# Pair interactions of a recommendation tower on Trainium2: twelve of 32 product slots per tile turned, their sums by 32-column weights of ones

### What does this kernel compute?

```python
p = emb_inputs[:, ROW_IDX]
q = emb_inputs[:, COL_IDX]
z = jnp.einsum('bne,hne,bnh->bn', p, kernel, q)
h = jnp.concatenate([z, dense_ctx], axis=1)
h = jnp.maximum(h @ W_top1 + b_top1, 0.0)
h = jnp.maximum(h @ W_top2 + b_top2, 0.0)
y = h @ W_top3
```

### What was edited?

Twelve of the 32 slots of a tile are **turned**: the four slots that pair group 0 with each of the groups 1, 2 and 3. In a turned slot K is the weight (64 rows, 128 columns: two pairs of 64) and eT moves (128 samples), eight matmuls of 128 columns (new L500). T then has the pairs' 64 elements on partitions, two pairs at a time, and the samples along the columns. DVE multiplies it with eT of group h, one block repeated eight times (new L392), into `prod_t`, a ring of 6. The sum over 64 elements is now one over partitions, which PE does: a weight of 32 columns holds ones in the upper half of the rows in one column and in the lower half in the next, zeros elsewhere. For each slot four matmuls of 256 columns go to the four 32-partition parts of psZ (new L524). Two turned slots form a **burst** of eight such matmuls, three steps after the second of them.

The other 20 slots (**upright**) are all reduced by DVE and ACT, 7 pairs on DVE and 9 on ACT (5 and 7 in "second"). `prod_b`, `EVERY` and the chunks go. z has 640 columns instead of 512: three blocks of upright ones (304 pairs, 16 dense, 64 zeros) and two blocks from psZ (192 pairs, 64 zeros), so the first layer has five blocks. eT is doubled. Steps of the transposes, of z and of the layers move, and the slots of a group are interleaved by `ORDER`.

```diff
-EVERY = 4
-CHUNKS = {4: range(0, 16), 8: range(16, 32), 12: range(32, 48), 16: range(48, 64)}
-LAST_CHUNKS = {3: range(0, 64)}
+TURNED_RING = 6
+BURST = 2
+SUM_LAG = 3
+QUAD = 32
+ORDER = ("first second",
+         "turned turned first turned second turned",
+         "cross turned first turned cross turned cross turned second cross",
+         "cross turned cross cross turned first cross cross turned cross cross turned second cross")
-TR_STEP = (-4, 2, 10, 20)
-Z_STEP = 6
-MLP_STEP = {("l1", 0): (1, 17), ("l1", 1): (1, 21), ("l1", 2): (1, 24), ("l1", 3): (1, 29),
-            ("l2", 0): (2, 16), ("l2", 1): (2, 21), ("l3", 0): (2, 25)}
-BEFORE_LAST_STEP = MLP_STEP | {("l2", 0): (2, 0), ("l2", 1): (2, 4), ("l3", 0): (2, 8)}
+TR_STEP = (-4, -1, 4, 15)
+TR_STEP_0 = (-1, 1, 4, 15)
+Z_STEP = 8
+MLP_STEP = {("l1", 0): (1, 11), ("l1", 1): (1, 18), ("l1", 2): (1, 21), ("l1", 3): (1, 25),
+            ("l2", 0): (2, 11), ("l2", 1): (2, 18), ("l3", 0): (2, 22)}
+BEFORE_LAST_STEP = MLP_STEP | {("l2", 0): (2, 1), ("l2", 1): (2, 6), ("l3", 0): (2, 11)}
...
-            return {16: 7 if s % 8 == 2 else 8, 12: 5}[SIZE[s]]
+            return {16: 7, 12: 5}[SIZE[s]]
...
             def multiply(t, s):
+                if kind == "turned":
+                    if s == first_turned[h]:
+                        dve.wait_ge(bank_free, ordinal["tr", t, h] + 1)
+                    n = turned_at[t, s] - TURNED_RING
+                    if n >= 0:
+                        dve.wait_ge(summed, n // BURST + 1)
+                    j = (GF * h) // 2 + a
+                    nc.vector.tensor_tensor(place_turned(t, s).rearrange("p (q b) -> p q b", b=P),
+                                            T[:, s_ring(t, s), :].rearrange("p (q b) -> p q b", b=P),
+                                            eT[:, u, j:j + 1, :].broadcast_to([P, 2 * GS, P]), ALU.mult).then_inc(mult_done, 1)
+                    return
...
             def products(t, s):
+                if kind == "turned":
+                    for m in range(GS):
+                        for x in (0, 1):
+                            rows = slice(x * D, x * D + D)
+                            last = nc.tensor.matmul(T[:, s_ring(t, s), x * BANK + m * P:x * BANK + (m + 1) * P],
+                                                    kst[rows, at + m * P:at + (m + 1) * P], eT[rows, t % 2, GS * g + m, :],
+                                                    start=True, stop=True)
+                    last.then_inc(t_ready, 1)
+                    return
...
-            def sum_chunk(n, hs):
-                for h in hs:
-                    last = nc.tensor.matmul(psZ[:, 0:P], prod_b[:, n % 2, :, h], ident[:, :], is_transpose=True,
-                                            start=(h == 0), stop=(h == D - 1))
+            def sum_burst(t, n):
+                pe.wait_ge(mult_done, NS * t + TURNED[BURST * n + BURST - 1] + 1)
+                for k in range(BURST * n, BURST * n + BURST):
+                    p = place_turned(t, TURNED[k])
+                    for c in range(P // QUAD):
+                        last = nc.tensor.matmul(psZ[c * QUAD:(c + 1) * QUAD, 0:2 * P], ones[:, QUAD - 2 - 2 * k:2 * QUAD - 2 - 2 * k],
+                                                p[:, 2 * c * P:(2 * c + 2) * P], start=(k == 0), stop=(k == len(TURNED) - 1))
+                last.then_inc(summed, 1)
...
```

More of the change, by code:

```diff
@@ L43, in plan @@
     for h in range(fields // GF):
[L44 to L47, removed]
         f = [GF * h + x for x in range(GF)]
[L49 to L53, removed]
+        cross = [(g, a) for g in CROSS_BLOCKS.get(h, ()) for a in range(GS)]
+        turned = [(g, a) for g in TURNED_BLOCKS.get(h, ()) for a in range(GS)]
+        for kind in ORDER[h].split():
+            if kind == "cross":
+                g, a = cross.pop(0)
+                slots.append(((kind, g, h, a), [[(GF * g + 2 * a + x, j) for j in f] for x in (0, 1)]))
+            elif kind == "turned":
+                g, a = turned.pop(0)
+                slots.append(((kind, g, h, a), [[(GF * g + 2 * m + x, j) for m in range(GS) for j in f[2 * a:2 * a + 2]]
+                                                for x in (0, 1)]))
+            elif kind == "first":
+                slots.append(((kind, h, h, None),
+                              [[(f[x], j) for j in f[2:8]] + [(f[4 + x], j) for j in f[6:8]] for x in (0, 1)]))
+            else:
+                slots.append(((kind, h, h, None),
+                              [[(f[2], j) for j in f[4:8]] + [(f[0], f[1]), (f[4], f[5])],
+                               [(f[3], j) for j in f[4:8]] + [(f[3], f[2]), (f[7], f[6])]]))
+        assert not cross and not turned
     return slots
@@ L65, in runs, with z_columns @@
     return out
[L68 to L79, removed]
+def z_columns(slots, dense):
+    at, k, columns = 0, 0, []
+    upright = sum(len(halves[0]) + len(halves[1]) for (kind, *_), halves in slots if kind != "turned")
+    blocks = -(-(upright + dense) // P)
+    for (kind, *_), halves in slots:
+        n = len(halves[0]) + len(halves[1])
+        if kind != "turned":
+            columns.append(list(range(at, at + n)))
+            at += n
+        else:
+            columns.append([blocks * P + q % 2 * P + q // 2 * QUAD + 2 * k + j for q in range(n // 2) for j in (0, 1)])
+            k += 1
+    return columns, upright, (blocks + 2) * P
 def dlrm_tower(nc, dense, ids, tables, W1, b1, W2, b2, W3, KT, out):
@@ L95, in dlrm_tower @@
     K_AT = [sum(SIZE[:s]) for s in range(NS)]
[L96 to L99, removed]
+    UPRIGHT = [s for s in range(NS) if SLOTS[s][0][0] != "turned"]
+    TURNED = [s for s in range(NS) if SLOTS[s][0][0] == "turned"]
+    Z_COLUMNS, DENSE_AT, z_rows = z_columns(SLOTS, DC)
+    Z_AT = {s: Z_COLUMNS[s][0] for s in UPRIGHT}
+    ZB = KC - 2
+    assert z_rows == KC * P and len(TURNED) <= QUAD // 2 and len(TURNED) % BURST == 0
+    assert sum(SIZE) == NP and 2 * D == P and TILES % 2 == 0
     STEPS = TILES * NS
@@ L120, in dlrm_tower @@
         for g in range(GROUPS):
-            uses.append((max(-1, NS * t + TR_STEP[g]), "tr", t, g))
+            uses.append((NS * t + (TR_STEP if t else TR_STEP_0)[g], "tr", t, g))
         if t < TILES - 1:
@@ L450, in products @@
                     pe.wait_ge(bank_free, ordinal["tr", t, g] + 1)
-                if kind != "cross":
+                if kind in ("first", "second"):
                     pe.wait_ge(bank_free, ordinal["tr", t, h] + 1)
```

118 lines of the change are left out of this document (62 added, 56 removed).

### Where does the old version spend its time?

How to read it: one execution, slowest core, us unless ns; L and a number is a source line. 1 busy time by engine, 2 the same in 40 slices (tenths; PEclk the granted TensorE clock), 3 DMA queues, 4 the chain that set the end, 5 groups by cost and what they waited for, 6 DMA issues and landing times.

```text
span 914.5 us, 17660 instructions
## 1 busy us (share of the span) xinstructions
PE 824.4 (90%) x4484; PEld 501.1 (55%) x4484; DVE 790.7 (86%) x1024; ACT 811.7 (89%) x6304; POOL 488.1 (53%) x526
## 2 busy tenths in 40 slices
PE   2779899998999989999898999989999898999998
PEld 1336355564655636465564755646555564655657
DVE  1899999789989899889989899978999789988793
ACT  0899999889998999989999899988999889998895
POOL 7777765455555555555555556555555455553000
PEclk9899999999999999999999999989999999999999
DMA  4741111011111111111111111100111011110000
GB/s 117 245 147 28 27 26 21 18 21 21 22 21 19 21 20 23 19 20 22 22 20 21 21 20 21 21 20 17 21 22 20 18 22 20 22 22 15 1 2 1
DMA packets 26983, 28.04 MB, mean 31 GB/s; under 512 B 13561, under 2 KB 14594, under 8 KB 26882
## 3 DMA queue, kind: packets, MB, share of 16 engines
q0 software_dynamic: 16384, 16.81, 9.6%
q1 hardware_dynamic: 10498, 10.11, 3.5%
HBM read 26.87 MB, written 0.01 MB: 29 GB/s over the span
## 4 chain that ended last, share of the span: by engine, by line
PE 54%; ACT 20%; DVE 17%; issue 6%; POOL 2%; DMA 0%; DVEq 0%; POOLq 0%
PE T L462 27%; ACT prod L317 18%; PE psZ L472 18%; DVE prod L376 9%; PE psE L420 6%; DVE z L389 4%; DVE prod_b L376 4%; PE psE L407 2%; POOL E L260 2%; ACT eT L292 1%; PE psE L415 1%; PE T L420 1%; ACT h1T L299 0%; ACT zT L309 0%; DMA E<-tbl,idx 0%
## 5 line engine op out<-in xcount | busy, mean ns | idle before, releaser
L317 ACT ACTIVATE prod<-prod 128x64 f32<-128x64 f32 x3072 | 737.6, 245 | 14.8 <-DVE prod L376 13.0
L260 POOL DMA_INDIRECT E<-tbl,idx x512 | 483.0, 943 | 351.4 <-DVE prod L376 172.8
L317 ACT ACTIVATION_READ_ACCUMULATOR prod<-prod 128x1 f32 x3072 | 585.3, 191 | 0.0
L462 PE MATMUL T<-kst,eT 64*128 64x512 f32 (+5 forms) x2688 | 521.6, 511 | 30.2 <-DVE prod L376 16.8
L376 DVE TENSOR_TENSOR prod<-T,E 128x1024 f32<-128x1024 f32 x288 | 346.6, 1218 | 70.9 <-PE T L462 66.3
L462 PEld LDWEIGHTS T<-kst,eT 64*128 64x128 f32 x2688 | 236.9, 188 | 224.7 <-issue 141.6
L389 DVE TENSOR_REDUCE z<-prod 128x8 f32<-128x512 f32 (+2 forms) x384 | 242.7, 632 | 0.0
L472 PEld LDWEIGHTS psZ<-ident,prod_b 128*128 128x128 f32 x1024 | 155.1, 258 | 34.8 <-issue 33.0
L472 PE MATMUL psZ<-ident,prod_b 128*128 128x128 f32 x1024 | 166.3, 316 | 0.0
L376 DVE TENSOR_TENSOR prod_b<-T,E 128x1024 f32<-128x1024 f32 x96 | 116.6, 1215 | 0.0
L420 PE MATMUL psE<-zT,w 128*128 128x256 f32 (+1 forms) x256 | 65.5, 402 | 27.0 <-ACT eT L292 26.3
(11 more groups left out here) (26 smaller groups left out, 93.3 us busy)
## 6 DMA issues: line engine op xcount, KB each, us to landing
E<-tbl,idx POOLq DMA_INDIRECT x512, 2.4
kst<-K_T SPq DMA_DIRECT2D x28, 256.0 KB, 5.2
w<-W_top SPq DMA_DIRECT2D x1, 1024.0 KB
kst<-K_T SPq DMA_DIRECT2D x4, 192.0 KB, 5.8
w<-W_top SPq DMA_DIRECT2D x1, 512.0 KB
z<-dense_ctx SPq DMA_DIRECT2D x16, 8.0 KB, 1.6
idx<-ids SPq DMA_DIRECT2D x1, 240.0 KB, 6.2
y_out_dram<-y SPq DMA_DIRECT2D x7, 1.0 KB
```

Of the source, the lines that this page charges most:

```text
L260: nc.gpsimd.indirect_dma_start(out=E[:, u, f, :], out_offset=None, in_=tables[f], in_offset=bass.IndirectOffsetOnAxis(ap=idx[:, t, f:f + 1 ...
L317: last = nc.scalar.activation(x, x, ACT.Copy, accum_out=z[:, t % 2, Z_AT[s] + m:Z_AT[s] + m + 1])
L462: last = nc.tensor.matmul(T[:, s_ring(t, s), x * BANK + m * D:x * BANK + (m + w) * D], eT[rows, i // 2, :], kst[rows, at + m * D:at + (m + ...
```

### How long did it take before?

| | |
|---|---|
| time, median of 3 runs | 914.67 us (913.3 to 919.67) |
| the profiled execution's own time | 916.32 us |
| its span | 914.5 us |
| PE busy | 824.4 us (90%) |
| ACT busy | 811.7 us (89%) |
| DVE busy | 790.7 us (86%) |
| POOL busy | 488.1 us (53%) |

### What was expected?

It took each tile as a PE stage then an ACT stage, no engine alone the limit. 14 x -4.7, +7 (start), -3.5 (tile 15) and -1.5 (tail) sum to -63.8: 851 us, eight-in-ten range 828 to 922.

### Faster or slower?

The edit saved 8.4% of the run time.

The changed kernel takes **838.86 us** (median of 4 runs, 838.47 to 840.08) against 915.56 for the kernel before in runs beside it: ratio **0.916, interval 0.9125 to 0.9195**. Forecast were 851 us, with 828 to 872 for the likeliest case. The profiled execution has a span of 836.7 us (914.5 before).

What follows compares the result with a forecast made beforehand.

Steps and rivals of the forecast that it cites:

- tile 15: Last tile, 56.1 us before: stages priced at 52.5 us, so -3.6, taken as -3.5 us.
- Column groups abreast: Sums on PE: four column groups run at once, so a burst of 16 records takes 1.0 us.
- the upper bound: Sums on PE: if the 16 records run one after another at 0.25 us, a burst takes 4.0 us; chance 0.17.
- Turned slots: Products on PE, 12 slots a tile: 0.96 us each, like an upright slot, bounds 0.85 and 1.9 us.
- The sum by stages: Each tile cut into slots 0-7, 8-17 and 18-31, longest engine taken in each: 49.8 and 47.9 us, mean 48.9.
- The allowance of 0.9 for lumps: Per tile: one wait such as DVE's 0.82 us added for uneven work, making 48.9 us 49.8.
- the forecast 24.1: Slots 18 to 31 with three first layers: PE is longest at 24.1 us, with two bursts counted.
- The tiles before: Tiles of the kernel before: 53.8 us with second layers, 55.2 with first layers, 54.5 on average.
- ACT as the leader of slots 18 to 31: Slots 18 to 31 without first layers: ACT is longest at 22.7 us, against PE 19.6 and DVE 20.9.
- The start: Tile 0: PE waits before slot 5 for group 2's gathers until near 36.3 us; +7 us (3 to 10).
- The tail: After the last tile's last multiply, 16.7 us before: transposes go, a burst and a fifth block come, -1.5 us.
- these go: After the last multiply: the 3.62 us in which ACT waited for PE's transposes disappear.

Runs made afterwards that it cites:

- whole weights: The changed kernel with 128-column weights of ones in place of the 32-column ones in each burst: 1047.27 us, ratio 1.145.
- The share of 8: The changed kernel with 8 pairs of each 16-pair upright slot on DVE and 8 on ACT, instead of 7 and 9: 845.28 us, ratio 0.924.
- idle work: The changed kernel with 40 idle transposes of the identity while PE waits for ACT's last reductions in the last tile: 836.82 us, ratio 0.914.
- free sums alone: The kernel before with 62 of the 64 accumulating transposes of each tile left out, some sums wrong: 866.55 us, ratio 0.947.

### Why was the prediction right, step by step?

The median is 12 us below the forecast of 851 us and inside the range of 828 to 872. Between the two traces, the span's 77.8 us split into four parts; the forecast's four add up to 63.8.

| part | forecast | measured |
|---|---|---|
| tiles 1 to 14 | 14 x -4.7 = -65.8 | 767.3 to 687.4: -79.9, or 14 x -5.7 |
| up to tile 1 | +7 | 74.4 to 80.1: +5.7 |
| tile 15 | -3.5 | 56.1 to 51.8: -4.3 |
| tail | -1.5 | 16.7 to 17.4: +0.7 |

- **Column groups abreast**, the unknown term: right, 1.00 us a burst. No row before showed two column groups; the price was carried over from the way in which the row halves run. The guess held, and the whole sum hung on it: with whole weights a burst is 3.62 us (the upper bound was 4.0) and the same kernel is slower than before.
- **Turned slots**: right, 1.00 us with a change of tiling, 0.89 without. The rule of the Trainium skill (TensorE: Matmul & The Clock Gate, Part 3) that the prediction doubted, loads overlapping running matmuls only where the row group differs, did not hold here either: with 16 loads of 128 columns between the matmuls of the same two row groups the slot takes 0.89 us, and an upright one takes 0.86 for as many moving columns with 4 loads.
- **The sum by stages**: 48.9 us before the allowance, 49.3 measured. The allowance of 0.9 for lumps was the mis-sized term: 0.4 would do. The forecast also put two bursts in each stage. By their starts the windows of a tile hold one, two and three (16, 32 and 48 records of L524; columns: length, busy us of PE and PEld at that line), since PE is ahead of DVE. The third burst is 1.0 us, near the 1.2 us by which slots 18 to 31 with first layers, where PE is full, came out above the forecast 24.1.

```profile
421.35:431.62 10.27, 1.07 (x16) 0.42 (x16) 1.00 0.13 25
431.62:446.59 14.97, 2.14 (x32) 0.83 (x32) 1.00 0.13 24
446.59:471.85 25.26, 3.21 (x48) 1.25 (x48) 1.00 0.11 21
```

- **The tiles before** were 54.8 us on average and not 54.5. Three of them (2, 10 and 12) took 56.8 to 58.4 us, where their neighbours with first layers took 55.2: in just these three the granted clock fell to 0.50 (1.2 GHz), four times in all. PE had been busy for 4.7 to 5.0 of the 6.8 us before each fall. The changed kernel held 1.00 from 40.3 to 821.9 us. So some 6.4 us of the 79.9 come from a clock that the kernel before lost and the changed kernel did not; the forecast did not ask about it. First the four falls of the kernel before, then the changed kernel:

```profile
174.20:177.60 3.40, 3.40 (x8) 2.20 (x8) 1.33 (x2) 1.69 (x15) 1.76 (x2) 0.50 0.10 18
597.50:600.80 3.30, 3.30 (x8) 2.24 (x7) 1.26 (x2) 1.67 (x14) 1.84 (x2) 0.50 0.12 25
614.60:617.90 3.30, 3.30 (x13) 1.96 (x14) 0.18 (x2) 2.55 (x21) 0.94 (x1) 0.50 0.13 25
710.10:713.50 3.40, 3.40 (x9) 2.19 (x9) 0.93 (x1) 1.89 (x15) 1.52 (x2) 0.50 0.17 34
```

```profile
40.30:821.90 781.60, 752.33 (x7223) 492.59 (x7219) 728.12 (x950) 716.25 (x5602) 457.50 (x486) 1.00 0.13 28
```

- **ACT as the leader of slots 18 to 31** was half right. The share of 8 shows that DVE's chain counts there as much as ACT's.
- **The start**: right in mechanism and nearly in size. DVE waited 7.27 us at slot 2 and 7.36 at slot 5, and PE's gap ended at 36.98 us for the forecast 36.3. The half clock behind it, a "perhaps" of the forecast, came: 0.50 until 40.2 us.
- **The tail was wrong**, by 2.2 us. The step that failed is "these go": the 3.62 us of ACT's wait went, but PE, which had been busy in them, now stood 4.74 us. Granted clock in the windows around them, changed kernel and then with idle work:

```profile
818.00:822.80 4.80, 0.07 (x4) 0.02 (x1) 2.21 (x4) 4.56 (x39) 0.00 (x0) 0.91 0.00 0
822.80:824.60 1.80, 0.88 (x3) 0.49 (x3) 0.00 (x0) 0.77 (x2) 0.00 (x0) 0.50 0.00 0
824.60:831.40 6.80, 6.66 (x40) 6.50 (x40) 0.00 (x0) 1.17 (x4) 0.00 (x0) 0.69 0.00 0
```

```profile
818.38:824.90 6.52, 4.91 (x43) 4.68 (x43) 2.13 (x4) 5.24 (x40) 0.00 (x0) 1.00 0.00 0
824.90:829.70 4.80, 4.70 (x40) 4.54 (x40) 0.00 (x0) 1.11 (x4) 0.00 (x0) 1.00 0.01 3
```

  The clock fell to 0.50, the lower of its two levels (1.2 GHz), and the first layer ran at 0.69 on average. With idle work at 1.00 the tail takes 15.4 us, 1.3 less than before, near the forecast 1.5: the clock is nearly all of this miss. I had seen this at the start and not asked for it at the end.

### What carries over to other kernels?

When work leaves an engine, cost it by stage, with each stage's next engine beside it: free sums alone gave 48 us in the kernel before, since DVE stood right behind PE. Matmuls with 32-column weights that write to different 32-partition parts of PSUM ran abreast here, four at a time and in both orders that were tried; that made the difference between a loss (+14.5%) and a gain (-8.4%). And where removed work had filled a wait of PE, ask what clock the matmuls behind that wait will find.

### What did the runs show of the hardware?

- Four column groups run abreast in fp32, with both passes: 16 records of 256 columns in 1.00 us, against 3.62 us with 128-column weights. With the matmuls ordered by group the burst takes 1.02 us (840.00 us in all, against 838.86).
- A change between the tilings 64 x 128 and 128 x 32 costs little: six more bursts a tile, each with a change in and out, cost 0.66 us of time, and where PE is the bound 0.3 to 0.4 us for each burst.
- Idle fp32 transposes held PE's clock at 1.00 through 4.6 us in which it had fallen to 0.50 without them. The Trainium skill (TensorE: Matmul & The Clock Gate, Part 4) says that transposes don't engage the full clock as matmuls do. The trace disagrees, at least for keeping a clock that is already full; whether they would raise it no run here shows. The kernel before shows the same: its last 64 transposes filled PE from 894.7 to 904.1 us, at 1.00 throughout.

```profile
894.70:904.10 9.40, 9.40 (x65) 9.40 (x66) 4.07 (x8) 6.23 (x52) 0.00 (x0) 1.00 0.00 0
```

- A multiply on DVE whose SBUF operand is one block of 128 repeated eight times costs what the other costs: 1.214 us mean, against 1.213 for the upright ones.
